# Layer 2 sums 512 destinations at a time from rows of x1, with the weight applied per group and the support made in quads beside the first group

**Profile.** The page is one execution under the profiler, slowest core; times in us unless marked ns, Lnnn a source line. Parts: engine busy times, 40 slices in busy tenths (PEclk is TensorE's granted clock), DMA queues, the critical chain, the costliest instruction groups (busy, mean ns, idle before and its releaser), DMA issues. The chain is left out here.

```text
span 3415.8 us, 57991 instructions
## 1 busy us (share of the span) xinstructions
PE 3133.9 (92%) x18824; PEld 2349.7 (69%) x18824; DVE 2534.5 (74%) x4753; ACT 2166.4 (63%) x2353; POOL 1741.2 (51%) x774
## 2 busy tenths in 40 slices
PE   0899989898889899988998899999999999999999
PEld 0555555565555555655555788888888888888888
DVE  7998999898989998999994655555555555555555
ACT  5887888888888888888885733344333444344433
POOL 4999999999999999999994000000000000000000
PEclk9999999999999999999999999999999999999999
DMA  6899999999999999999996855555555555555553
GB/s 240 227 244 225 249 237 243 231 238 232 236 239 245 233 243 232 248 228 245 234 242 133 253 201 197 197 197 198 194 201 200 199 192 198 197 197 198 194 199 107
DMA packets 678232, 737.88 MB, mean 216 GB/s; under 512 B 554160, under 2 KB 611952, under 8 KB 611952
## 3 DMA queue, kind: packets, MB, share of 16 engines
q1 hardware_dynamic: 678000, 735.07, 75.8%
HBM read 575.28 MB, written 25.46 MB: 176 GB/s over the span
## 5 line engine op out<-in xcount | busy, mean ns | idle before, releaser
L568 PE MATMUL acc<-x_parts,wT_hi 128*128 128x512 f16 x4096 | 1375.5, 385 | 165.6 <-DMA wT_lo<-logits 141.0
L1025 PE MATMUL a_acc<-support,edges_hi 128*128 128x512 f32 x4096 | 1449.3, 399 | 8.4 <-DVE edges_lo L959 8.4
L302 POOL TENSOR_TENSOR logits<-logits,scores 128x1024 f32<-128x1024 f32 x512 | 1214.3, 2396 | 89.4 <-ACT logits L337 70.9
L1028 PE MATMUL a_acc<-support,edges_lo 128*128 128x256 f32 x4096 | 1151.2, 281 | 0.0
L571 PE MATMUL acc<-x_parts,wT_lo 128*128 128x256 f16 x4096 | 1129.9, 276 | 0.2 <-issue 0.2
L959 DVE TENSOR_TENSOR edges_lo<-edges,edges_hi 128x1024 fp32r<-128x1024 f32 x512 | 626.9, 1225 | 640.2 <-ACT edges_hi L928 640.2
L928 ACT ACTIVATE edges_hi<-edges 128x1024 fp32r<-128x1024 f32 x512 | 543.1, 1061 | 867.5 <-PE a_acc L1028 862.4
L1025 PEld LDWEIGHTS a_acc<-support,edges_hi 128*128 128x128 f32 x4096 | 770.6, 188 | 201.3 <-issue 8.7
L568 PEld LDWEIGHTS acc<-x_parts,wT_hi 128*128 128x128 f16 x4096 | 405.4, 99 | 662.8 <-DMA wT_lo<-logits 166.6
L1028 PEld LDWEIGHTS a_acc<-support,edges_lo 128*128 128x128 f32 x4096 | 774.8, 189 | 0.0
L437 DVE TENSOR_SCALAR absent<-logits 128x1024 f32<-128x1024 f32 x512 | 626.4, 1224 | 46.1 <-issue 34.3
(11 more groups left out here) (81 smaller groups left out, 950.6 us busy)
## 6 DMA issues: line engine op xcount, KB each, us to landing
logits<-in_adj SPq DMA_DIRECT2D x256, 1024.0 KB, 5.3
edges<-in_adj_turned SPq DMA_DIRECT2D x256, 1024.0 KB, 4.8
y_rows<-y SPq DMA_DIRECT2D x64, 130.0 KB, 5.2
y_again<-y_rows SPq DMA_DIRECT2D x32, 260.0 KB, 4.1
x_rows<-x SPq DMA_DIRECT2D x32, 260.0 KB, 4.4
x_again<-x_rows SPq DMA_DIRECT2D x64, 130.0 KB, 3.8
logits<-in_x SPq DMA_DIRECT2D x4, 2048.0 KB, 16.7
y<-in_x SPq DMA_DIRECT2D x64, 128.0 KB, 5.1
```

Source lines behind the costliest of these rows:

```text
L302: pool.tensor_tensor(chunk(o + 1, k), chunk(o, k), scores[:, k * GROUP:(k + 1) * GROUP], ALU.mult).then_inc(scaled, 1)
L568: pe.matmul(acc[off % 2][:, :], wT_hi[:, k % RING, tile], x_parts[:, j, :, :].rearrange("p a d -> p (a d)"), start=(j == 0), stop=(j == NB ...
L1025: pe.matmul(acc[off % SLOTS][:, :], high[:, k % RING, tile], support[:, j, :, :].rearrange("p a d -> p (a d)"), start=(j == 0), stop=(j == ...
L1028: mm = pe.matmul(acc[off % SLOTS][:, D:2 * D], low[:, k % RING, tile], support[:, j, 0, :], start=False, stop=(j == NB - 1), skip_group_ch ...
```

**Timings so far.**

| what | value |
|---|---|
| time, median of 3 runs | 3395.94 us (3393.54 to 3419.84) |
| the profiled execution's own time | 3417.54 us |
| its span | 3415.8 us |
| PE busy | 3133.9 us, 92% |
| VectorE, ScalarE, GpSimd busy | 2534.5, 2166.4, 1741.2 us |
| chain that ended last | PE 42%, of it L1025 28% and L1028 14% |
| granted TensorE clock, mean | 0.987 |
| L1025, 512 columns | 4096 matmuls, mean 399 ns |
| L1028, 256 columns | 4096 matmuls, mean 281 ns |
| block tail, means | message 492, y 418, stats 428, mean_var 177, root 277, rstd 156, result 413 ns |

**Reference program.**

```python
def _L0_gnn_ref(inputs, adj, H_v):           # layer 0
    ...
    return weights @ inputs                  # masked softmax of adj * scores over each row

def _L1_gnn_ref(x, adj, W):                  # layer 1 ("layer 2" of the kernel's stages)
    A_hat = adj + jnp.eye(adj.shape[0], dtype=adj.dtype)
    d_inv_sqrt = jnp.sum(A_hat, axis=1) ** (-0.5)
    A_norm = d_inv_sqrt[:, None] * A_hat * d_inv_sqrt[None, :]
    support = x @ W.T
    out = A_norm @ support
    return jax.nn.relu(out)

x = _layernorm(x + _L0_gnn_ref(x, adj, L0_gnn_H_v), axis=-1)
x = _layernorm(x + _L1_gnn_ref(x, adj, L1_gnn_W), axis=-1)
```

**Modification.** The weight product moves behind the aggregation. The layer now sums rows of x1, scaled by the degree factor, over the edges, and multiplies the sums by the weight once per group of 512 destinations. The operands swap sides: the support is the weight operand (128 x 128, in halves of D), and the edges are the moving operand, 512 columns wide, in three matmuls per tile and half (high by high, low by high, high by low), into an accumulator that is turned. Adding the own rows (the identity in A_hat) becomes eight fp32 matmuls per group against the identity (`add_own`), and the weight product turns the sums back in eight fp32 matmuls (`turn_back`) that run at step 2 of the next group. `prepare_support`, its barrier and the second scratch are gone: x1 is made from y in quads of four blocks beside the first group, and made again from y for each group's own rows and residual. The adjacency is laid out in groups of 512 destinations, the weight comes in turned, and the edge buffer has 4 places where it had 6. The tail runs over the four blocks of a group in steps 4 to 17 of the next group, and the four blocks are stored together. TensorE's program is written out for all 17 periods; the other engines keep a loop.

```diff
--- before.py
+++ after.py
-PLACES = 6
+PLACES = 4
+BLOCKS = 4
+WIDE = BLOCKS * P
+NG = N // WIDE
...
+def load_edges(sp, adj_turned, edges, edges_in, group, c):
+
+    tiles = LOAD // WIDE
+    sp.dma_start(edges[:, c % PLACES, :].rearrange("p (t i) -> p t i", i=WIDE),
+                 adj_turned[bass.ds(group, 1), :, c * tiles:(c + 1) * tiles, :
                             ].rearrange("a p t i -> (a p) t i")
-                 ).then_inc(edges_in[place], 16)
-
-
-def prepare_support(nc, adj_turned, w, y_rows, x1_rows, ident, support, edges, edges_in):
-
-
-    BUFS = 4
-    PAIR = 2
-    PAIRS = NB // PAIR
-    LOOPS = 5
-    LAST = 3 + LOOPS * BUFS
+                 ).then_inc(edges_in[c % PLACES], 16)
+
+
...
+def convolution_layer(nc, adj_turned, w_turned, y_rows, out, ident):
+
+
+    SPLIT_AHEAD = 3
+    TILES_A_STEP = GROUP // WIDE
+    GROUP_STEPS = NB // TILES_A_STEP
+    GROUP_LOADS = GROUP_STEPS // 2
+    Y_BUFS = 3
+    Q_AHEAD = 1
+    COPY_AT, TURN_AT, TAIL_AT, TAIL_EVERY = 0, 2, 4, 4
+    STORE_AT, Y_AT, ROOT_AT, OWN_AT, ADD_AT = 20, 20, 23, 24, 29
+
     with ExitStack() as ctx:
         def sb(name, shape, dt):
             return ctx.enter_context(nc.sbuf_tensor(name, shape, dt))
@@ -611,337 +606,210 @@
...
+        def quad_at(t, k):
+
+            if t == -1 and k >= GROUP_STEPS - 2 * Q_AHEAD and k % 2 == 0:
+                return (k - GROUP_STEPS) // 2 + Q_AHEAD
+            if t == 0 and k % 2 == 0 and k // 2 + Q_AHEAD < NG:
+                return k // 2 + Q_AHEAD
+            return None
+
...
+            def root_of_quad(q):
+                u = q % Y_BUFS
+                act.wait_ge(y_loaded[u], 16 * (q // Y_BUFS + 1))
+                if q >= Y_BUFS:
+                    act.wait_ge(inverted_in, q - Y_BUFS + 1)
+                act.activation(root_in[:, u, :, :], y_in[:, u, :, D:D + 2], ACT.Sqrt
+                               ).then_inc(rooted_in, 1)
+
+            def high_support(q):
+                act.wait_ge(normal_in, q + 1)
+                act.activation(support[:, BLOCKS * q:BLOCKS * (q + 1), 0, :],
+                               y_in[:, q % Y_BUFS, :, 0:D], ACT.Copy).then_inc(support_hi, 1)
+
...
+            def copy_sums(r, off):
+                n = of(r, off)
+                act.wait_ge(multiplied, GROUP_STEPS * (n + 1))
+                if not (isinstance(r, int) and n == 0):
+                    act.wait_ge(turned_back, n)
+                for h in range(2):
+                    act.activation(sums[:, h, :], acc[off % 2][h][:, :], ACT.Copy
+                                   ).then_inc(copied, 1)
+
...
+            def invert_quad(q):
+                u = q % Y_BUFS
+                dve.wait_ge(rooted_in, q + 1)
+                dve.reciprocal(dinv_in[:, u, :, :], root_in[:, u, :, :]).then_inc(inverted_in, 1)
+                dve.wait_ge(inverted_in, q + 1)
+                dve.tensor_tensor(gain_in[:, u, :, :], dinv_in[:, u, :, 0:1], dinv_in[:, u, :, 1:2],
+                                  ALU.mult).then_inc(gained_in, 1)
+                dve.wait_ge(gained_in, q + 1)
+                for a in range(BLOCKS):
+                    ins = dve.tensor_scalar(y_in[:, u, a, 0:D], y_in[:, u, a, 0:D],
+                                            y_in[:, u, a, D + 2:D + 3], gain_in[:, u, a, :],
+                                            ALU.subtract, ALU.mult)
+                ins.then_inc(normal_in, 1)
+
+            def low_support(q):
+                dve.wait_ge(support_hi, q + 1)
+                dve.tensor_tensor(support[:, BLOCKS * q:BLOCKS * (q + 1), 1, :],
+                                  y_in[:, q % Y_BUFS, :, 0:D],
+                                  support[:, BLOCKS * q:BLOCKS * (q + 1), 0, :].bitcast(F32),
+                                  ALU.subtract).then_inc(support_lo, 1)
+
...
+            def own_rows(r, off):
+                n = of(r, off)
+                dve.wait_ge(rooted_again, n + 1)
+                dve.reciprocal(dinv[:, :, :], root_again[:, :, :]).then_inc(inverted, 1)
+                dve.wait_ge(inverted, n + 1)
+                dve.tensor_tensor(gain[:, :, :], dinv[:, :, 0:1], dinv[:, :, 1:2], ALU.mult
+                                  ).then_inc(gained, 1)
+                dve.wait_ge(gained, n + 1)
+                if not (isinstance(r, int) and n == 0):
+                    dve.wait_ge(own_added, n)
+                    dve.wait_ge(stored, 16 * n)
+                for a in range(BLOCKS):
+                    ins = dve.tensor_scalar(own[:, a, :], x1[:, a, 0:D], x1[:, a, D + 2:D + 3],
+                                            gain[:, a, :], ALU.subtract, ALU.mult)
+                ins.then_inc(own_ready, 1)
+
+            def x1_rows(r, off):
+                n = of(r, off)
+                dve.wait_ge(own_ready, n + 1)
+                for a in range(BLOCKS):
+                    ins = dve.tensor_scalar(x1[:, a, 0:D], x1[:, a, 0:D], x1[:, a, D + 2:D + 3],
+                                            dinv[:, a, 1:2], ALU.subtract, ALU.mult)
+                ins.then_inc(x1_ready, 1)
+
+            def add_residual(r, off, a):
+                b = BLOCKS * of(r, off) + a
+                if a == 0:
+                    dve.wait_ge(x1_ready, of(r, off) + 1)
+                else:
+                    dve.wait_ge(tail, TAIL_STEPS * b)
+                dve.wait_ge(message_ready, b + 1)
+                dve.tensor_tensor(y[:, :], message[:, :], x1[:, a, 0:D], ALU.add).then_inc(tail, 1)
                 dve.wait_ge(tail, TAIL_STEPS * b + 1)
-                dve.tensor_tensor(total_lo[:, :], acc[u][:, D:2 * D], own[:, :],
-                                  ALU.add).then_inc(tail, 1)
+                dve.bn_stats(stats[:, :], y[:, :]).then_inc(tail, 1)
                 dve.wait_ge(tail, TAIL_STEPS * b + 2)
-                dve.tensor_tensor(total[:, :], acc[u][:, 0:D], total_lo[:, :],
-                                  ALU.add).then_inc(totalled, 1)
-
-            def add_residual(r, off):
-                u, b = off % SLOTS, value(r, off)
-                dve.wait_ge(message_ready, b + 1)
-                dve.tensor_tensor(y[:, :], message[:, u, :], x1[:, u, 0:D],
-                                  ALU.add).then_inc(tail, 1)
-                dve.wait_ge(tail, TAIL_STEPS * b + 3)
-                dve.bn_stats(stats[:, :], y[:, :]).then_inc(tail, 1)
-                dve.wait_ge(tail, TAIL_STEPS * b + 4)
                 dve.memset(carrier[:, :], 0.0)
                 dve.bn_aggr(mean_var[:, :], stats[:, :]).then_inc(varied, 1)
 
-            def normalise(r, off):
-                u, b = off % SLOTS, value(r, off)
...
         def _(pe):
-            def period(r, off, t):
-                if not does(t, 0):
-                    return
-                pe.wait_ge(slots_free, value(r, off) + 1)
-                for k in range(STEPS):
-                    pe.wait_ge(lo_ready, STEPS * value(r, off) + k + 1)
-                    for i in range(TILES):
-                        j = k * TILES + i
-                        tile = slice(i * P, (i + 1) * P)
-                        pe.matmul(acc[off % SLOTS][:, :], high[:, k % RING, tile],
-                                  support[:, j, :, :].rearrange("p a d -> p (a d)"),
-                                  start=(j == 0), stop=(j == NB - 1), skip_group_check=True)
-                        mm = pe.matmul(acc[off % SLOTS][:, D:2 * D], low[:, k % RING, tile],
-                                       support[:, j, 0, :], start=False, stop=(j == NB - 1),
-                                       skip_group_check=True)
+            def turn_back(n, off):
+                if n == 0:
+                    pe.wait_ge(w_in, 16)
+                pe.wait_ge(copied, 2 * (n + 1))
+                if n > 0:
+                    pe.wait_ge(message_ready, BLOCKS * n)
+                for a in range(BLOCKS):
+                    for h in range(2):
+                        mm = pe.matmul(rows[:, a, :], sums[:, h, a * P:(a + 1) * P], wT[:, h, :],
+                                       start=(h == 0), stop=(h == 1), skip_group_check=True)
+                mm.then_inc(turned_back, 1)
+
+            def add_own(n, off):
+                pe.wait_ge(own_ready, n + 1)
+                for a in range(BLOCKS):
+                    for h in range(2):
+                        mm = pe.matmul(acc[off % 2][h][:, a * P:(a + 1) * P],
+                                       own[:, a, h * P:(h + 1) * P], ident[:, :],
+                                       start=False, stop=False, skip_group_check=True)
+                mm.then_inc(own_added, 1)
+
+            def period(t):
+                for k in range(GROUP_STEPS):
+                    if k == TURN_AT and t > 0:
+                        turn_back(t - 1, t - 1)
+                    if t == NG:
+                        continue
+                    if k == 0 and t >= 2:
+                        pe.wait_ge(copied, 2 * (t - 1))
+                    if k == ADD_AT:
```

(174 more changed lines are left out.)

196 lines of the change are left out of this document (29 added, 167 removed).

**After the run.** Change in run time: -1.0%.

The changed kernel takes 3374.26 us (median of 4 runs, 3370.87 to 3380.82) against 3407.89 us for the kernel before in the same comparison (4 runs). The ratio is 0.9899 with a 95% interval from 0.9856 to 0.9943: about 1% faster, 34 us by the medians.

A forecast was written before the change was run, and what follows sets the result against it. TensorE alone, by the columns it streams, was taken to bound layer 2. Terms -82 + 6 + 57 + 30 + 14 = +25 on 3396 gave about 3420 us; predicted 3418, range 3365 to 3438.

The forecast's parts named there:

- The price by columns: Layer 2's edge matmuls on TensorE: cost follows columns, not matmul count; 0.235 us per new matmul, 1444 us, as before.
- second witness: Old stage's fp32 product on TensorE, one load a record: 0.236 us a record (1.89 / 8), supporting the price by columns.
- The base and the pace: Whole-kernel sum: started from 3396 us, with layer 2's edge matmuls on TensorE at 0.353 us a pair.
- The rival: TensorE's edge matmuls: fewer loads over wide streams return up to 20 ns each; 3350 us; over 1% faster, chance 0.17.
- The earlier start: Layer 2's first matmul, then at 1960.7 us, comes at an estimated 1878.5 us, 82 earlier.
- The first group: Layer 2's first group is held by VectorE, 6.0 us a quad against TensorE's 5.65: 6 us lost.
- The added work: On TensorE: weight product 3.8 us a group, 57 over 15 groups; own rows 1.9 us, 30 over 16.
- The end: After the last edge matmul: copying sums, last product, four block tails at 2.65 us; about 20 us against 6, 14 more.

**Why the prediction was wrong.**

It forecast 3418 us in a range of 3365 to 3438, within 1% of before and rather slower; measured were 3374.26 us and a ratio of 0.9899. The time lies in the range, which is 73 us wide, but the direction is wrong.

**The main cause.** Three large moves all but cancel. Layer 2's first edge matmul comes 81.2 us sooner after layer 1, the weight products and own rows that now stand in TensorE's stream cost 80.4, and the time from the last edge matmul to the end is 11.8 longer: +11 us in all. The measured gain is in the edge matmuls, which stream the same 3.1 million columns in 6144 instructions where there were 8192. In the profiled executions they took 1449 us before and 1396 after, 53 less. Each fp32r matmul costs about 13 ns beside its columns, at both widths that were run. With all streams of the changed kernel split from 512 to 256 columns, 6144 matmuls more, the stretch from the first to the last edge matmul grew from 1476.0 to 1556.7 us, 13.1 ns each. With only the low-edge stream split, 2048 more in the widths and order of before, it grew to 1502.1, by 26 us. With the two halves of that stream side by side it grew by 33; the kernel before took 1428.7 us in that order and 1421.7 alternating over both halves of the accumulator, the same 7 us, so these belong to the order. So the count gives 26 us. Which operand is loaded and which streams gives nothing: all streams 256 wide, the old layer took 1476.7 us and the new one 1476.3 without its products and own rows.

The other part of the 53 us, 27 us, stands only against half of the executions of the kernel before. Its times lie in two clusters (21 from 3384 to 3403 us and 22 from 3415 to 3437 in all), and its profile is of the upper one. With its low-edge matmul adding to one half of the accumulator, that kernel showed a stretch of 1449.1 us in an execution of 3425, and with it adding to both halves in turn one of 1421.7 in an execution of 3399. That the unaltered kernel runs at the faster pace in its lower cluster is inferred from this, as no such execution of it was profiled. The changed kernel is some 20 us faster than the lower cluster and 46 faster than the upper; by the terms, -81 + 80 + 12 - 26 = -15, and -42 with the slower pace.

**The price by columns, the step that failed.** The prediction split a pair's 0.353 us into 0.235 us for 512 columns and 0.118 for 256, took this for a price by columns, and put the edge matmuls at 1444 us, unchanged. They took 1396 (0.227 us each). The starts within an alternating pair lie 0.23 and 0.12 us apart in the timeline, which fits the split, but they do not say what each matmul would cost alone: all narrow, the matmuls took 0.120 us each in both kernels; all wide, 0.227; the sum is 0.347, and before's profile had 0.353. With 0.227 in place of 0.235 and all other terms kept, the forecast of 3420 becomes 3372 us. That this meets the measured 3374 is in part luck, because the 3396 us under the sum were of the faster executions, whose edge matmuls seem to take 1422 and not 1449 us.

**Its second witness was misread.** The prediction took 0.236 us a record from the old stage's fp32 product, 1.89 us over 8 records, and these 1.89 us run to the end of the last one's pipeline. The trace of before has the starts as well:

```profile
1889.74 0.59 PE L821 MATMUL product<-wT,x1T 128*128 128x256 f32 x2
1890.17 0.60 PE L810 MATMUL x_turned<-ident,x 128*128 128x128 f32 x4
```

Two records take 0.43 us from start to start, 0.216 each, and so does the new product, 3.45 us for 16. Nothing there supported 0.235 for a matmul of 512.

**The base and the pace were of two clusters.** The sum started from the median of 3396 us, an execution of the lower cluster, and used the pace of a profile of 3417.54 us. The spread of the three times, 26 us, was there to see and was as large as the sum of all changes (25).

**The rival was named and held too small.** The way to the other side was that fewer loads over wide streams give back up to 20 ns on each matmul; it had a time of 3350 us, and a gain of over 1% had a chance of 0.17. The fixed cost is per matmul, the change gave back what 2048 of them cost, and the time came out half way between 3396 and 3350. Whether the weight load itself is the fixed cost was not tried: in every kernel here each matmul has a load of its own. The length of a load is not what a matmul pays: with all streams 256 wide, loads of 192 ns ran with matmuls 120 ns apart.

The Trainium skill, "TensorE: Matmul & The Clock Gate", section "Back-to-back issue gap", gives an isolated spacing of N / 2.4 + 2.5 ns, 216 for 512 columns. The fp16 pairs of layer 1 agree with it (0.325 us for 512 and 256), the fp32r matmuls of 512 stand 11 ns above it. The same section's sustained figure of about 131 ns for 512 columns is not what any stage here shows. By section "LDWEIGHTS (loading the stationary operand)" of the same page of the Trainium skill a load of 128 columns takes an estimated 107 ns. Its section "Weight-path perf modes — Fast Weight Load (FWL) and DoubleRow" says that the fast load is off for FP32 inputs. The loads recorded here last 188 ns in fp32r, far above that estimate, and 99 in fp16; that fp32r is the slower one agrees in direction, but no run changed the load alone.

**The earlier start was right.** It was put at 82 us and was 81.2, counted from layer 1's last matmul (which came 5.8 us later than before, in the same code). With all quads made ahead of the first group, the same kernel waited 76.7 us ahead of its first edge matmul instead of 18.2 and took 3441.09 us: 58.5 of the 81 are overlap, the rest is the simpler stage.

**The first group lost nothing, against 6 us forecast.** The prediction summed VectorE's means to 6.0 us a quad. Its reciprocals for the second and the third quad start 5.2 us apart:

```profile
1886.29 0.20 DVE L825 RECIPROCAL dinv_in<-root_in 128x8 f32<-128x8 f32 x1
...
1891.51 0.20 DVE L825 RECIPROCAL dinv_in<-root_in 128x8 f32<-128x8 f32 x1
```

Four scalings of 0.41 us run into each other and end in 1.38, and TensorE needs 24 x 0.227 = 5.4 us a quad. No idle time of TensorE stands between its edge matmuls of the first group.

**The added work was sized well.** Products and own rows were forecast at 57 + 30 us and cost 51.8 + 28.6; the kernels with all streams 256 wide, one with the old layer and one with the new, differ by 80.0 us in this stretch. The end was forecast 14 us longer and is 11.8; the four chained block tails, put at 2.65 us each, follow each other by 2.1.

**What to carry to other kernels.**

When the same columns are streamed in fewer, wider matmuls, price each instruction: time the stream all wide and all narrow, and the difference gives the fixed part; an alternating pair read by its starts does not. Read a run of matmuls from start to start of what follows, never to the end of the record. Before summing terms of 20 us, look whether the times of the kernel before form one cluster, and which of them the profile belongs to.

**What the runs showed of the hardware that was not expected.**

The 13 ns beside the columns show at the granted clock of 2.4 GHz and not at 1.2. At the start of layer 2, with the granted clock at 0.50 from 1885.3 to 1889.5 us after 18 us of idle TensorE, matmuls of 512 columns start 0.43 us apart:

```profile
1886.31 0.63 PE L971 MATMUL a_acc<-edges_hi,support 128*128 128x512 f32 x1
1886.74 0.63 PE L965 MATMUL a_acc<-edges_hi,support 128*128 128x512 f32 x1
1887.17 0.63 PE L968 MATMUL a_acc<-edges_lo,support 128*128 128x512 f32 x1
```

In the kernel before, with the granted clock at 0.50 from 1960.7 to 1964.7 us, one of 512 takes 0.43 and one of 256 takes 0.21:

```profile
1961.45 0.63 PE L1025 MATMUL a_acc<-support,edges_hi 128*128 128x512 f32 x1
1961.88 0.41 PE L1028 MATMUL a_acc<-support,edges_lo 128*128 128x256 f32 x1
1962.09 0.63 PE L1025 MATMUL a_acc<-support,edges_hi 128*128 128x512 f32 x1
```

That is 0.83 ns a column at both widths and nothing beside it. Half of it, for the doubled clock, makes 0.213 us for 512 columns and 0.107 for 256; measured at 2.4 GHz were 0.227 and 0.120, 13 ns more at either width.

The kernel before alternated wide and narrow matmuls, the narrow ones all adding to one half of the accumulator, and its times came in two clusters. Profiled stretches of 1449 us (that kernel) and 1422 us (its variant over both halves) both had a granted clock of 1.00 from 2200 to 3200 us. Its variant with two narrow ones side by side (1428.7 us, 10 runs within 15 us) and the changed kernel (4 runs within 10 us) showed no second cluster. What sets the pace of an execution stays open.
